# Score tiles of the next batch placed ahead of value tiles, with statistics three batches ahead and y transposed earlier

## What was changed

On TensorE, the first six score tiles of the next batch alternate with single value tiles, so that five more value tiles of the first half follow them instead of two. The transpose of y moves from the start of an iteration (for b-2) to the end of the one before it (for b-1), ahead of the last two value tiles, and ScalarE copies it there. Key product and receptance move ahead of the last five score tiles, and the second half's value tiles are split 5, 5 and 3 around the work on the maxima instead of 3, 5, 3 and 2. VectorE takes the statistics of batch b+3 instead of b+2, normalises all keys of a batch in one operation, and forms the gated value earlier; ScalarE's roots and GpSimd's Newton steps move earlier in the iteration. Values and queries are loaded into rings of six buffers instead of four, and the loads of an iteration on batch b are for b+4 instead of b+3. The first and the last iterations have lists of their own.

```diff
-KEY_PARTS = ((0, EARLY), (EARLY, KT))
-NK = len(KEY_PARTS)
...
-RAW_AHEAD = 3
+RING = 6
+RAW_AHEAD = 4
...
             def iteration(b):
                 old, new, ahead = b.shift(-2), b.shift(2), b.shift(RAW_AHEAD)
...
-                        do(load_raw, ahead)
-                        do(load_queries, ahead)
-                    do(write_line, new)
-                    do(store, old)
-                    do(read_rows, new)
+                    load_xq(ahead)
+                    return
+                do(load_keys, new)
+                do(load_xt, new)
+                do(load_raw, ahead)
+                do(load_xq, ahead)
+                do(write_line, new)
+                do(store, old)
+                do(read_rows, new)
...
             def iteration(b):
-                nxt, prev, old, new = b.shift(1), b.shift(-1), b.shift(-2), b.shift(2)
-                if is_last(prev):
+                nxt, prev, old, new, third = b.shift(1), b.shift(-1), b.shift(-2), b.shift(2), b.shift(3)
...
+                if prev.last():
                     residual_with_bias(prev)
-                if not is_last(old):
+                if not old.last():
                     do(mix, old, 0)
                 do(mix, old, 1)
                 do(value_columns, nxt)
                 do(query_bias, nxt)
-                if not is_last(prev):
+                if not prev.last():
                     do(residual_with_bias, prev)
-                do(query_roots, new)
+                if b.n == 0:
+                    query_roots(new)
+                do(newton, new)
                 do(root, prev, 0)
                 do(root, prev, 1)
-                do(newton, new)
-                if not is_last(old):
+                do(query_roots, third)
+                if not old.last():
                     do(final, old)
...
             def iteration(b):
                 nxt, prev, old = b.shift(1), b.shift(-1), b.shift(-2)
-                if b.known and b.n == -AHEAD:
-                    keep_clock_up(s_ps[1], 20)
-                if is_last(old):
-                    keep_clock_up(s_ps[5], 4)
+                if b.n == -2:
+                    return
+                if b.n == -1:
+                    first_batch()
+                    return
+                if old.last():
+                    keep_clock_up(s_ps[5], 5)
                 do(scores, b, 6)
                 do(queries, nxt)
-                if nxt.known and nxt.n == 0:
-                    transpose_queries(nxt)
-                    keep_clock_up(s_ps[1], 10)
-                do(transpose_y, old)
-                for i in (7, 8, 9, 12):
-                    do(scores, b, i)
-                if is_last(prev):
-                    keep_clock_up(s_ps[5], 8)
-                if is_last(old):
+                do(scores, b, 7)
+                if prev.last():
                     keep_clock_up(s_ps[5], 6)
                 do(key_product, old)
-                do(scores, b, 10)
                 do(receptance, old)
-                do(scores, b, 11)
-                if b.known and b.n == 0:
+                for i in SCORE_ORDER[8:]:
+                    do(scores, b, i)
+                if b.n == 0:
                     pe.wait_ge(zq_done, nxt.upto(1, 1))
-                    keep_clock_up(n_ps, 3)
-                if not is_last(prev):
-                    for n in range(0, 3):
+                    keep_clock_up(n_ps, 5)
+                if not prev.last():
+                    for n in range(0, 5):
                         do(pv, prev, 1, n)
                     do(transpose_tops, b)
-                    if b.known and b.n == 0:
+                    if b.n == 0:
                         keep_clock_up(n_ps, 5)
-                    for n in range(3, 8):
+                    for n in range(5, 10):
                         do(pv, prev, 1, n)
                     do(transpose_top_cols, b)
-                    if b.known and b.n == 0:
+                    if b.n == 0:
                         keep_clock_up(n_ps, 3)
-                    for n in range(8, 11):
+                    for n in range(10, KT):
                         do(pv, prev, 1, n)
                 for n in range(BANKS):
                     do(shift_scores, b, n)
-                if not is_last(prev):
-                    for n in range(11, KT):
-                        do(pv, prev, 1, n)
-                if nxt.known and nxt.n == 0:
-                    transpose_first_keys(0)
-                    transpose_first_keys(1)
-                    scores(nxt, 0)
-                    scores(nxt, 1)
-                    transpose_first_keys(2)
-                    scores(nxt, 2)
-                    scores(nxt, 3)
-                    transpose_first_keys(3)
-                    scores(nxt, 4)
-                    scores(nxt, 5)
-                else:
-                    do(transpose_queries, nxt)
+                do(transpose_queries, nxt)
+                if not b.last():
                     for n in range(0, 3):
                         do(pv, b, 0, n)
-                    if is_last(prev) or is_last(old):
-                        keep_clock_up(s_ps[5], 3)
-                    do(value, old)
-                    for i in range(EARLY):
-                        do(scores, nxt, i)
-                        if i in (0, 1):
-                            do(pv, b, 0, 3 + i)
-                        if i in (2, 3, 4):
-                            for n in range(2 * i + 1, 2 * i + 3):
-                                do(pv, b, 0, n)
-                                if is_last(b):
-                                    pv(b, 1, n - 5)
-                    for n in range(11, KT):
-                        do(pv, b, 0, n)
-                        if is_last(b):
-                            pv(b, 1, n - 5)
-                    if is_last(b):
-                        for n in range(KT - 5, KT):
-                            pv(b, 1, n)
+                if prev.last() or old.last():
+                    keep_clock_up(s_ps[5], 3)
+                do(value, old)
+                if b.last():
+                    for n in range(0, 3):
+                        pv(b, 0, n)
+                for i in range(EARLY):
+                    do(scores, nxt, i)
+                    if i > 0:
+                        do(pv, b, 0, 2 + i)
+                        if b.last():
+                            pv(b, 1, i - 1)
+                for n in range(8, KT):
+                    if n == 11 and not prev.last():
+                        do(transpose_y, prev)
+                    do(pv, b, 0, n)
+                    if b.last():
+                        pv(b, 1, n - 3)
+                if b.last():
+                    for n in range(KT - 3, KT):
+                        pv(b, 1, n)
+                if prev.last():
+                    keep_clock_up(s_ps[5], 6)
+                    transpose_y(prev)
...
             def iteration(b):
                 nxt, prev, old, new = b.shift(1), b.shift(-1), b.shift(-2), b.shift(2)
-                if b.known and b.n == -AHEAD:
+                if b.n == -2:
                     load_constants()
                     gates()
-                do(queries, nxt)
-                if nxt.known and nxt.n == 0:
+                    queries(new)
+                    roots(new)
+                    return
+                if b.n == -1:
                     copy_queries(nxt)
                     copy_first_keys()
-                do(copy_y, old)
+                    begin_tops(nxt)
+                    roots(new)
+                    return
+                do(queries, nxt)
                 do(gate_and_relu, old)
+                if b.n != 0:
+                    do(roots, new)
                 do(zero_half, b)
                 do(copy_top_rows, b)
                 for n in range(0, 3):
                     do(exponentials, b, n)
-                if not (nxt.known and nxt.n == 0):
-                    do(copy_queries, nxt)
+                do(copy_queries, nxt)
                 for n in range(3, KT):
                     do(exponentials, b, n)
-                if nxt.known and nxt.n == 0:
-                    begin_tops(nxt)
+                if b.n == 0:
                     roots(new)
-                else:
-                    do(roots, new)
-                    do(normalise_x1, prev)
-                    do(begin_tops, nxt)
+                do(normalise_x1, prev)
+                do(begin_tops, nxt)
+                do(copy_y, prev)
...
-            def normalise_keys(c, n):
-                p, tiles = c.parity, slice(*KEY_PARTS[n])
-                if n == 0:
-                    dve.wait_ge(rows_in[p], c.loads(16))
-                    dve.wait_ge(ct_in[p], c.loads(16))
-                    if not c.first(2):
-                        dve.wait_ge(scores_done, c.shift(-2).upto(KT, KT))
+            def normalise_keys(c):
+                p, tiles = c.parity, slice(0, KT)
+                dve.wait_ge(rows_in[p], c.loads())
```

(161 more changed lines are left out.)

65 lines of the change are left out of this document (39 added, 26 removed).

## The program it belongs to

```python
def _L0_xattn_ref(query, key, value, inv_scale_factor, ...):   # query = layernorm(x), key = value = ctx_1024
    q, k, v = layernorm(query, ln1), layernorm(key, ln2), layernorm(value, ln3)
    probs = jax.nn.softmax(jnp.einsum('bqd,bkd->bqk', q, k) / inv_scale_factor, axis=2)
    return layernorm(jnp.einsum('bqk,bkd->bqd', probs, v), ln4)

def _L0_ffn_ref(x, W_r, W_k, W_v, mu_r, mu_k):                 # x_prev = x, one row later, zeros first
    xr, xk = mu_r * x + (1.0 - mu_r) * x_prev, mu_k * x + (1.0 - mu_k) * x_prev
    return sigmoid(xr @ W_r) * (square(relu(xk @ W_k)) @ W_v)

x = x + jnp.tanh(g_xattn[0]) * _L0_xattn_ref(layernorm(x), ctx_1024, ...)
x = x + jnp.tanh(g_ffn[0]) * _L0_ffn_ref(layernorm(x), ...)
# float32; x is (16, 256, 128), ctx_1024 is (16, 1601, 128)
```

## Where the time went without the edit

| | before |
|---|---|
| device time, median of 2 runs | 329.74 us (328.89 to 330.58) |
| profiled execution: time, span | 330.68 us, 328.7 us |
| granted TensorE clock, mean | 0.989 |
| busy: TensorE, VectorE, ScalarE, GpSimd | 86%, 72%, 61%, 39% of the span |
| DMA | 46.85 MB, mean 143 GB/s |
| key normalisation on VectorE (line 1003) | 30 operations, mean 1014 ns |

### Profiler output for the unedited kernel

One profiled execution on the slowest core, in us unless ns is written; L12 is line 12 of the kernel. 1 busy time (PEld: TensorE's weight loads), 2 busy tenths in 40 slices (PEclk: granted clock), 3 DMA queues, 4 the chain that ended last, 5 costly groups with the idle time before them and its releaser, 6 DMA issues.

```text
span 328.7 us, 6144 instructions
## 1 busy us (share of the span) xinstructions
PE 281.7 (86%) x1855; PEld 238.7 (73%) x1855; DVE 235.9 (72%) x636; ACT 200.2 (61%) x533; POOL 127.3 (39%) x285
## 2 busy tenths in 40 slices
PE   7597779798888889798888889897988888899984
PEld 7586768587776778686777868686877767787873
DVE  2756387777777787777777786877777777666552
ACT  3142618575765768575766658585757657585753
POOL 2331222516244443616253444526162444313250
PEclk9899799999999999999999999999999999999999
DMA  7934765454455575545555584655544560400001
GB/s 184 300 116 110 239 207 139 118 173 140 156 144 207 139 224 139 186 150 113 178 145 180 151 214 136 214 147 115 188 140 155 152 207 1 124 1 18 0 19 32
DMA packets 50753, 46.85 MB, mean 143 GB/s; under 512 B 3872, under 2 KB 48544, under 8 KB 50720
## 3 DMA queue, kind: packets, MB, share of 16 engines
q1 hardware_dynamic: 50144, 45.73, 47.7%
q10 hardware_dynamic: 576, 0.73, 1.1%
HBM read 44.11 MB, written 2.34 MB: 141 GB/s over the span
## 4 chain that ended last, share of the span: by engine, by line
issue 34%; POOL 26%; PE 17%; DVE 12%; ACT 6%; POOLq 1%; DVEq 0%; ACTq 0%
PE n_ps L579 5%; POOL r L482 5%; POOL half_var L397 5%; PE s_ps L531 4%; POOL mixed_k L448 3%; PE n_ps L603 3%; POOL rstd_x L439 3%; POOL xb L471 3%; DVE tops L1015 2%; DVE x L1100 2%; DVE st L1108 2%; PE s_ps L510 2%; ACT zq L787 2%; ACT rest_k L838 1%; ACT part_k L839 1%
## 5 line engine op out<-in xcount | busy, mean ns | idle before, releaser
L579 PEld LDWEIGHTS n_ps<-raw,probs 128*128 128x128 f32 x806 | 111.4, 191 | 31.5 <-issue 18.4
L579 PE MATMUL n_ps<-raw,probs 128*128 128x130 f32 x806 | 123.3, 281 | 12.3 <-ACT gate_in L850 7.7
L531 PE MATMUL s_ps<-q,keys_t 128*128 128x256 f32 x416 | 116.0, 383 | 2.0 <-issue 1.7
L819 ACT ACTIVATE probs<-s_ps,log_rstd 128x256 f32<-128x256 f32 x208 | 79.1, 497 | 9.6 <-PE s_ps L554 9.6
L531 PEld LDWEIGHTS s_ps<-q,keys_t 128*128 128x128 f32 x416 | 68.9, 192 | 6.1 <-issue 2.4
L482 POOL TENSOR_TENSOR r<-ve,minus_half 128x2 f32<-128x2 f32 x32 | 22.6, 707 | 116.4 <-DVE ve L1083 116.4
L1015 DVE TENSOR_TENSOR tops<-tops,s_ps 128x512 f32<-128x512 f32 x80 | 54.8, 685 | 13.2 <-PE s_ps L531 9.1
L968 DVE BATCH_NORM_STATS2 stats<-raw 128x6 f32<-128x256 f32 x112 | 41.9, 414 | 0.1
L1003 DVE TENSOR_TENSOR keys_t<-ct,rstd_rows 128x768 f32<-128x768 f32 (+1 forms) x30 | 30.4, 1014 | 3.2 <-DMA rstd_rows<-rstd_line 3.2
L787 ACT ACTIVATE zq<-n_ps,rstd_x 128x129 f32<-128x129 f32 x32 | 10.0, 365 | 34.7 <-PE n_ps L603 34.7
L397 POOL TENSOR_SCALAR half_var<-stats 128x13 f32<-128x13 f32 x16 | 16.3, 1020 | 19.2 <-DVE stats L968 17.8
(11 more groups left out here) (114 smaller groups left out, 415.4 us busy)
## 6 DMA issues: line engine op xcount, KB each, us to landing
raw<-in_ctx SPq DMA_DIRECT2D x15, 832.0 KB, 6.0
ct<-in_ctx_t SPq DMA_DIRECT2D x15, 832.0 KB, 7.9
rstd_rows<-rstd_line SPq DMA_DIRECT2D x15, 832.0 KB, 6.2
xq<-in_x SPq DMA_DIRECT2D x16, 128.0 KB, 5.6
xt<-in_x_t SPq DMA_DIRECT2D x16, 128.0 KB, 5.2
out_x<-result SPq DMA_DIRECT2D x16, 128.0 KB, 1.8
raw<-in_ctx SPq DMA_DIRECT2D x1, 448.0 KB, 8.7
raw<-in_ctx SPq DMA_DIRECT2D x1, 384.0 KB, 7.1
```

Source lines behind the costliest of these rows:

```text
L531: nc.tensor.matmul(scores_at(i), keys_t[p][:, i * P:(i + 1) * P], q[p][:, :], start=begins, stop=True, skip_group_check=True).then_inc(sco ...
L579: last = nc.tensor.matmul(u_at(c, t), probs[c.parity][0:r, i, t * P:(t + 1) * P], raw[c.place][0:r, i, :], start=n == 0, stop=n == KT - 1, ...
L819: nc.scalar.activation(probs[p][:, i, :], scores_at(i), ACT.Exp, bias=log_rstd[p][:, i:i + 1]).then_inc(exp_done, 1)
```

## Measured

The edit saved 2.8% of the run time.

The changed kernel takes 321.12 us (median of 9 runs, 319.92 to 321.82), the kernel before 330.09 us (median of 8 runs beside it). The ratio is 0.9721, with an interval of 0.97 to 0.9743: faster by 2.8%, or 9.0 us. The prediction was 315 us, with a range of 307 to 325.

The account below looks back on a forecast made before the run. With three TensorE waits (about 1.6 us a batch) gone, VectorE's chain was to bound the kernel. Saving 0.9 to 1.1 us of 18.3, 15 times, about 15 us, gave 315 us, range 307 to 325.

Parts of the forecast that it names:

- the held read: First value sums: VectorE reads them only after a turn waiting on GpSimd; TensorE's wait, about 0.8 us a batch, should go.
- the number of the period: Steady stretch: one batch falls from 18.29 us to an estimated 17.2 to 17.4 us.
- y early: y transposed and copied an iteration earlier: TensorE's waits for gate's input (0.5 us) and mixed keys (0.3 us) should go.
- VectorE would set the pace: Key normalisation, one operation of about 2.0 us before the second read, makes read and TensorE wait some 0.5 us more.
- the ends would stay as before: Outside the steady gain of 0.9 to 1.1 us, 15 times, the ends were to stay much as before.
- The path to slower: Row read sharing its queue's bandwidth lands 2 us late: about 19.2 us a batch, 343 us in all; slower given 0.09.

## Review

### Why the kernel became faster, and why by less than forecast

**The main cause.** The kernel became 9.0 us faster because VectorE reads the first half's value sums at once. Before, VectorE turned (transposed) the key norms in front of that read and stood 1.02 us for GpSimd's Newton steps, and TensorE could not reuse the bank of the sums: it waited 0.87 us for the read in a steady iteration (11.3 us in 13 waits), now 0.17. The evidence is a kernel that is the old one but for this: with the read put ahead of the turn it took 321.38 us (ratio 0.9739, 0.9701 to 0.9776), and the full change took 321.12 (0.9721, 0.97 to 0.9743). Its period fell from 18.29 to 17.62 us. The changed kernel reaches the same in another way, with statistics a batch earlier, so that the norms are ready at the turn, and the turn waits for nothing there. No run moved the statistics alone.

VectorE's order of issue is what held the read: its sums were there, and the step in front of it waited. By the Trainium skill, PSUM — Partial Sum Buffer, section "Engine vs sequencer instructions", the queues of ScalarE, VectorE and GpSimd are strictly first in, first out; the trace agrees, the read following the turn by 0.14 us (168.75 to 168.89).

**Right: the held read, and the number of the period.** The prediction said that the turn would no longer wait and that a steady iteration would take 17.2 to 17.4 us. It took 17.32 on average (207.88 us in 12 iterations) against 18.29.

**Partly right: y early.** The prediction said that the waits for the gate's input and the mixed keys would go once y, the normalised input of the feed-forward part, is transposed an iteration sooner. The first went (6.6 us in 12 iterations to 0). TensorE still waits 0.38 us in front of the key product, as the timeline of the changed kernel shows (rows between these left out):

```profile
163.53 0.63 ACT L812 ACTIVATE zq<-n_ps,rstd_x 128x129 f32<-128x129 f32 x2 [0.17 <-PE n_ps L622]
164.30 0.67 PE L655 MATMUL n_ps<-mixed_k,w_t 128*128 128x256 f32 x2 [0.38 <-POOL mixed_r L454]
```

The mixed keys were ready at 163.44. The product also needs the bank that ScalarE empties for the scaled queries (`zq`), and that copy ended at 164.16, 0.14 us ahead of the product. The row names the other mixed input, `mixed_r`, which ended at 164.16 too, but the product does not read it. The copy itself could not begin sooner: it waited for the query products, and the key product now stands only one score tile behind these. And y early is no gain by itself: put into the old kernel alone it took 340.25 us, and put on top of the moved read 334.73 us against 321.38, because, as the traces read, TensorE then waits 1.4 us for the joined maxima, which come behind late score tiles and statistics operations. In the changed kernel, with the statistics out of that place and five value tiles over it, all the rest of the change takes the period from 17.62 us, that of the old kernel with the read moved, to 17.32, 3.6 us in 12 iterations.

**Wrong: that VectorE would set the pace.** The prediction had VectorE's chain, with the one long key normalisation in front of the second read, as the limit, and 0.5 us lost at that read. VectorE does come late to that read, since the sums are there at 171.71 us and it begins at 172.28, right behind the key normalisation. But TensorE does not wait for it any more (3.5 us in 12 iterations before, none now), since it has the shift products to form, waits for ScalarE's exponentials and transposes the queries first. One more operation of 0.41 us on VectorE in each of 13 iterations left the time at 320.82 us. Such operations follow each other in 0.33 us here, so a limit on VectorE would have added about 4.3 us (an estimate, 13 x 0.33). The number for the period came out right by luck, as the reason behind it did not hold; most of the chain of waits that ends last now lies on TensorE (51% of the span).

**Wrong: that the ends would stay as before.** This, and to a smaller part the count of iterations, makes the forecast of 315 us into 321. The forecast had 15 iterations at about 1 us, 15 us. Measured in the profiled executions, 12 iterations gained 11.6 us and the two before them 1.5 together. That is 1.9 us less than forecast. The beginning, the last iteration and the end then gave back 0.5, 0.4 and 2.7 us. The end, counted from the products that shift the last batch's scores, took 26.83 us, against 24.16. In the last but one iteration the gated value of batch 14 now stands ahead of the last batch's residual, and VectorE waits 2.32 us for ScalarE's gate, which it needs, with no other batch to fill the time. With only this step put back the end took 23.55 us. The kernel then took 315.94 and 318.48 us in the two faster of four executions (ratio 0.9604, 0.9524 to 0.9683) and 320.69 and 321.05 in the others, so the time at the end is better shown than the whole time. What the moved y and the rest bring over the moved read in the steady iterations, 3.6 us, is spent at the ends, 2.65 of it behind the last shift products, and the full change ends where the one moved step does.

**No effect: the order of score and value tiles.** It is the most visible part of the change, and the prediction gave it no price. With the old order back in, the changed kernel took 321.01 us.

**The path to slower** did not come about in the steady stretch: the row read still lands 6.1 us after its issue (6.2 before), although the values behind it take 10.3 us instead of 6.0. In the profiled execution VectorE stood for the rows in the first two iterations only, 2.19 and 1.42 us; before, 3.22 us in the first. It came about once elsewhere: in the profiled execution of the kernel with the gated value put back, one row read took 8.5 us, VectorE stood 1.03 us for it, and that iteration took 19.56 us instead of 17.3.

### What to carry to other kernels

Look in each engine's list for a step that waits and is followed by one that another engine needs: moving the needed step ahead can be worth as much as a restructuring, as here (8.7 us, against 9.0 for the whole change). Before deferring or advancing a chain, look at what stands in the list around the place where its results are used, since a removed wait can come back elsewhere, as it did here at the joined maxima (1.4 us an iteration). Price the first and the last iterations by themselves; a step that costs nothing in the steady stretch may stand in front of the only chain left at the end.

### What was not expected of the hardware

GpSimd's first Newton operation, on 128 x 13 elements, took 1.16 us in most iterations of the kernel before and 0.21 us in the changed one (medians 1155 and 207 ns over 16). In the first it began within 0.01 us of VectorE's key normalisation and ended 0.07 us behind it. The timeline of the kernel before:

```profile
166.25 1.16 POOL L397 TENSOR_SCALAR half_var<-stats 128x13 f32<-128x13 f32 x1
166.26 1.08 DVE L1003 TENSOR_TENSOR keys_t<-ct,rstd_rows 128x896 f32<-128x896 f32 x1
```

That is 0.95 us of the chain to the turn, about as much as the turn waited. The Trainium skill, SBUF — State Buffer, section "SBUF: two separate sides", says that a VectorE operation with two inputs from SBUF and a GpSimd operation that reads SBUF lock each other out of a shared pair of ports for a whole instruction; these two rows agree with it. So do two others: in an early iteration of the kernel before the operation began 0.31 us after a key normalisation and ended 0.06 us behind it, 0.84 us long, and in the changed kernel it once began inside a VectorE operation that has one of its two inputs in PSUM, and still took 0.21 us. No run here moved this operation alone, so what it would have brought by itself is open.

At the end of the changed kernel, behind an idle stretch of 3.38 us (the wait for the last y at 309.61 us), TensorE's granted clock was 0.66 of 2.4 GHz on average from 310 to 315 us, so it was at the lower level of 1.2 GHz for part of it, and the last key product took 1.21 us instead of 0.70. With the gated value put back, the wait there was 0.57 us, the granted clock of the same stretch was 1.00, and the product took 0.70.
